# Decays inside the batch, a last norm in its own bank, expert routing by batch with the scatter in the same stage, and the scan's constants loaded early

## The edit

Features: VectorE and ScalarE do a batch's decay in that batch (ScalarE behind the copy of `k`, VectorE behind group 5), and the squares of its keys too. The last batch's norm goes to bank 4 instead of bank 3 and is placed before `pg1` on TensorE and before the copies of `g` on ScalarE. Scan: its four constants get memory in the features and are loaded there. Routing: the loops are unrolled; each batch goes all the way to its slots, a running count per expert (`ahead`) takes the place of the scan over all tiles, the copies on GpSimd are gone, and GpSimd issues each batch's indirect DMAs in this same block.

```diff
 # features, VectorE
                     group(b, 1)
-                    if b:
-                        decay(b - 1)
                     group(b, 2)
...
                     group(b, 5)
-                decay(B - 1)
+                    decay(b)
                 normalised_key(B - 1)
 # features, ScalarE
                 for b in range(B):
-                    if b:
-                        decay(b - 1)
-                        key_squares(b - 1)
                     a.wait_ge(*pe.at("pr", b))
...
                     i.then_inc(*act("k"))
+                    decay(b)
                     for h in range(2):
                         a.wait_ge(*pe.at(f"pv{h}", b))
...
                     nc.scalar.activation(low[0:64, :], bank[2][0:64, :], ACT.Copy).then_inc(*act("la"))
-                    if b == B - 1:
-                        decay(b)
-                        key_squares(b)
+                    key_squares(b)
                     a.wait_ge(*pe.at("pa2", b))
...
                     nc.scalar.activation(low[:, :], bank[6][:, :], ACT.Tanh).then_inc(*act("lg"))
+                    if b == B - 1:
+                        key_norm(b)
                     for h in range(2):
...
-                key_norm(B - 1)
 # features, TensorE
                     if b < B - 1:
                         mix(b + 1)
+                    else:
+                        key_norm(b)
                     t.wait_ge(*dve.at("x5", b))
...
                         miu(b + 1, 1)
-                    else:
-                        key_norm(b)
                 bonus(B - 1)
 # bank of the norm
+        def norms(b):
+            return bank[4 if b == B - 1 else 3][:, :]
 # the scan's constants, now behind the last input rows in the features' loads
+                for dst, src in ((m.levelmask, g["level_masks"]), (m.reset, g["chunk_reset"]),
+                                 (m.eye64, g["eye_twice"]), (m.bound, g["carry_bound"])):
+                    sp.dma_start(full(dst), src).then_inc(m.masks_in, 16)
 # routing, GpSimd
-                with po.Fori(0, B) as b:
-                    turn_free(po, m, b, pe, dve, act)
-                    nc.gpsimd.tensor_copy(xs[:, :, :], m.x[:, ds(TPB * b, TPB), :]).then_inc(*pool("xs"))
+                po.wait_ge(m.rows_zero, 16)
+                for b in range(B):
+                    po.wait_ge(*dve_b.at("idx", b))
+                    for i in range(TPB * b, TPB * b + TPB):
+                        for k in range(2):
+                            nc.gpsimd.indirect_dma_start(out=m.rows_in, out_offset=idx(k, i), in_=m.x[:, i, :], in_offset=None,
+                                                         bounds_check=SLOTS - 1, oob_is_err=False).then_inc(m.scattered, 16)
 # routing, TensorE (transposes read m.x, banks by b % 2)
+                def order(b):
+                    if b == 0:
+                        t.wait_ge(weights_in, 32)
+                    t.wait_ge(*dve_a.at(f"ah{TPB - 1}", b))
+                    t.wait_ge(*dve_b.at("pick", b - 2))
+                    product(nc, sbank[b % 2][:, 0:TPB * E8], [(upto[:, :], label[:, rows(b), :].rearrange("p t e -> p (t e)")),
+                                                              (m.ones[:, :], ahead[:, rows(b), :].rearrange("p t e -> p (t e)"))]).then_inc(*pe_s("seq"))
+                transposes(0)
+                transposes(1)
+                gates(0)
+                transposes(2)
+                order(0)
+                gates(1)
+                transposes(3)
+                order(1)
+                gates(2)
+                order(2)
+                gates(3)
+                order(3)
 # routing, VectorE: choose(b) is logits, top 2, labels and
+                    for q, i in enumerate(tiles):
+                        if i:
+                            v.wait_ge(*(dve_a.at(f"ah{q - 1}", b) if q else dve_a.at(f"ah{TPB - 1}", b - 1)))
+                        tt(ahead[:, i + 1, :], ahead[:, i, :], label[:, i, :], ALU.add).then_inc(*dve_a(f"ah{q}"))
 # place(b) is the former work from `pick` to `idx` on the tiles of one batch
+                choose(0)
+                for b in range(B):
+                    place(b)
+                    if b + 1 < B:
+                        choose(b + 1)
 # experts, GpSimd
-                po.wait_ge(m.rows_zero, 16)
-                for i in range(NT):
-                    for k in range(2):
-                        nc.gpsimd.indirect_dma_start(out=disp, out_offset=idx(k, i), in_=m.x[:, i, :], in_offset=None,
-                                                     bounds_check=SLOTS - 1, oob_is_err=False).then_inc(scattered, 16)
```

More of the change, by code:

```diff
@@ L113, in rwkv_memory @@
     m.y = m.w
+    m.levelmask = sb("rw_levelmask", [P, 4, P], U32)
+    m.reset = sb("rw_reset", [P, D])
+    m.bound, m.eye64 = sb("rw_bound", [P, NT, 2]), sb("rw_eye64", [P, 64])
+    m.masks_in = sem("rw_masks_in")
     m.v, m.g, m.bonus = sb("rw_v", [P, NT, D]), sb("rw_g", [P, NT, D]), sb("rw_bonus", [P, NT, 4])
@@ L484, in key_norm @@
                     a.wait_ge(*dve_t.at("a", b - 1))
-                    nc.scalar.activation(rn[:, :], bank[3][:, :], ACT.Sqrt).then_inc(*act_t("nrm"))
+                    nc.scalar.activation(rn[:, :], norms(b), ACT.Sqrt).then_inc(*act_t("nrm"))
                 mix(0)
                 for b in range(B):
-                    if b:
-                        decay(b - 1)
-                        key_squares(b - 1)
                     a.wait_ge(*pe.at("pr", b))
@@ L566, in key_norm @@
                     t.wait_ge(*act_t.at("sq", b))
-                    product(nc, bank[3][:, :], [(m.ones[:, :], squares[:, :, c, :]) for c in range(DC)]).then_inc(*pe_t("nrm"))
+                    product(nc, norms(b), [(m.ones[:, :], squares[:, :, c, :]) for c in range(DC)]).then_inc(*pe_t("nrm"))
                 def bonus(b):
@@ L689, in rwkv_scan @@
         S = sb("rs_S", [P, NCH + 1, DC, N1])
-        levelmask = sb("rs_levelmask", [P, NL, 4 * CH], U32)
-        reset = sb("rs_reset", [P, W2])
+        levelmask, reset, bound, eye64 = m.levelmask, m.reset, m.bound, m.eye64
         zeros = sb("rs_zeros", [P, P])
-        bound = sb("rs_bound", [P, NT, 2])
-        eye64 = sb("rs_eye64", [P, N1])
         bank = [pb(f"rs_p{i}", [P, 512]) for i in range(8)]
@@ L729, in rwkv_scan @@
         with nc.Block() as block:
[L730 to L734, removed]
             @block.gpsimd
@@ L738, in _ @@
                 begin(po, pool)
-                po.wait_ge(masks_in, 64)
+                po.wait_ge(m.masks_in, 64)
                 for it in range(0, NT):
@@ L796, in _ @@
                 stt = nc.vector.scalar_tensor_tensor
-                v.wait_ge(masks_in, 64)
+                v.wait_ge(m.masks_in, 64)
                 nc.vector.memset(left[:, :, 0, 0:1], 0.0)
@@ L1422, in expert_memory @@
     m.W3 = [sb(f"me_W3_{e}", [P, FC5, D]) for e in range(NE5)]
-    m.zeroed, m.rows_zero, m.zero_row = sem("me_zeroed"), sem("me_rows_zero"), sem("me_zero_row")
+    m.zeroed, m.rows_zero, m.zero_row, m.scattered = sem("me_zeroed"), sem("me_rows_zero"), sem("me_zero_row"), sem("me_scattered")
     m.w_in = [sem(f"me_w_in{e}") for e in range(NE5)]
@@ L1440, in moe_route @@
         upto = sb("mr_upto", [P, P])
-        first = sb("mr_first", [P, E8, NT])
         expert = sb("mr_expert", [P, NT, E8])
-        xs, xT = sb("mr_xs", [P, TPB, D]), sb("mr_xT", [P, DC, T])
+        xT = sb("mr_xT", [P, 2, DC, T])
         logits = sb("mr_logits", [P, NT, E8])
@@ L1447, in moe_route @@
         hot = sb("mr_hot", [P, 2, NT, E8])
-        label = sb("mr_label", [P, NT, E8])
-        before, seq = sb("mr_before", [P, E8, NT]), sb("mr_seq", [P, NT, E8])
-        tot = sb("mr_tot", [P, E8, NT])
+        label, ahead = sb("mr_label", [P, NT, E8]), sb("mr_ahead", [P, NT + 1, E8])
         pick = sb("mr_pick", [P, 2, NT, E8])
@@ L1453, in moe_route, with rows @@
         bank = [pb(f"mr_p{i}", [P, 512]) for i in range(4)]
[L1454 to L1459, removed]
+        lbank = [pb(f"mr_l{i}", [P, 512]) for i in range(2)]
+        sbank = [pb(f"mr_s{i}", [P, 512]) for i in range(2)]
+        gate_in, weights_in = sem("mr_gate_in"), sem("mr_weights_in")
+        signal = lambda name, steps: Steps(sem(f"mr_{name}"), steps, 2)
+        pe_x, pe_l, pe_s = signal("tensor_x", "xT"), signal("tensor_l", "lg"), signal("tensor_s", "seq")
+        act = signal("scalar", "xT")
+        dve_a = signal("vector_a", "lg top topi topf hot label " + " ".join(f"ah{q}" for q in range(TPB)))
+        dve_b = signal("vector_b", "pick pos over cap slot1 slot2 slot idx")
         act2 = Steps(sem("mr_scalar2"), "exp")
-        dve2 = Steps(sem("mr_vector2"), "top topi topf hot label tot scan before seq pick pos over cap slot1 slot2 slot "
-                     "idx diff one w1 w2")
+        dve2 = Steps(sem("mr_vector2"), "diff one w1 w2")
+        idx = lambda k, i: bass.IndirectOffsetOnAxis(ap=m.slot[:, k, i:i + 1], axis=0)
+        def rows(b):
```

(110 more changed lines are left out.)

3 lines of the change are left out of this document (removed).

## The program it belongs to

```python
# recurrent features, for each token
r = r_in @ rW.T; v = v_in @ vW.T; g = jnp.tanh(g_in @ g_A) @ g_B
w = -jax.nn.softplus(-(w_miu + jnp.tanh(w_in @ w_A) @ w_B)) - 0.5      # decay
k = k_in @ kW.T + jnp.tanh(k_in @ k_A) @ k_B
k = k / jnp.maximum(jnp.linalg.norm(k, axis=-1, keepdims=True), 1e-12)
a_gate = jax.nn.sigmoid(a_time + a_in @ a_A @ a_B) * 2.0
kk = k * jnp.exp(jnp.minimum(w * 0.5, 0.0))
y = wkv7(r, w, kk, v, -k, k * a_gate)                                  # the scan
bonus = (r * k * x_time).sum per head * v
# expert routing: 8 experts, top 2, capacity 320
gate_logits = xt @ Wg + bg
top_v, top_i = jax.lax.top_k(gate_logits, 2)
expert_label = jax.nn.one_hot(top_i, E).sum(axis=1)
seq = jnp.cumsum(expert_label, axis=0) * expert_label
valid = (seq > 0) & (seq <= capacity)
flat_idx = where(valid, expert * capacity + seq - 1, E * capacity)
buf = zeros.at[flat_idx].set(xt)                                       # the scatter
```

## The kernel as it stood

| | before |
|---|---|
| median of 3 runs | 3865.46 us (3864.11 to 3868.03) |
| profiled execution | 3865.45 us |
| its span | 3863.6 us |
| TensorE matmul busy | 3009.4 us (78%) |
| VectorE busy | 2915.5 us (75%) |
| ScalarE busy | 1831.7 us (47%) |
| GpSimd busy | 1801.0 us (47%) |
| mean granted TensorE clock | 0.861 |

### Its profile

The page is one execution under the profiler, slowest core; times in us unless marked ns, Lnnn a source line. Parts: engine busy times, 40 slices in busy tenths (PEclk is TensorE's granted clock), DMA queues, the critical chain, the costliest instruction groups (busy, mean ns, idle before and its releaser), DMA issues. The chain is left out here.

```text
span 3863.6 us, 56971 instructions
## 1 busy us (share of the span) xinstructions
PE 3009.4 (78%) x22726; PEld 1637.7 (42%) x22726; DVE 2915.5 (75%) x3910; ACT 1831.7 (47%) x2899; POOL 1801.0 (47%) x897
## 2 busy tenths in 40 slices
PE   8957778846539937899888998889888899667823
PEld 3446667733327723343343434434344343234412
DVE  4656666675511135999999999999999999996688
ACT  2432222213301106677566766677666776523434
POOL 0000000012230032878888888888888888861100
PEclk9967676568759968999999999999999999897966
DMA  1000000000113332344434444434444344331000
GB/s 42 0 6 4 4 4 4 4 7 19 58 62 119 122 96 86 134 146 147 162 136 142 139 144 164 141 135 146 140 160 146 131 151 142 131 109 36 0 21 22
DMA packets 120593, 344.10 MB, mean 89 GB/s; under 512 B 14747, under 2 KB 45554, under 8 KB 119570
## 3 DMA queue, kind: packets, MB, share of 16 engines
q1 hardware_dynamic: 114450, 331.94, 25.2%
q0 software_dynamic: 3072, 6.00, 0.7%
q10 hardware_dynamic: 2816, 2.62, 0.2%
HBM read 328.25 MB, written 14.68 MB: 89 GB/s over the span
## 5 line engine op out<-in xcount | busy, mean ns | idle before, releaser
L1961 POOL TENSOR_TENSOR mb_h<-mb_h,mb_BC 128x1024 f32<-128x1024 f32 x512 | 1212.6, 2389 | 406.8 <-DVE mb_h L2208 406.8
L2208 DVE TENSOR_TENSOR_SCAN mb_h<-mb_dA,mb_bx 128x1024 f32<-128x1024 f32 x512 | 1170.4, 2286 | 24.0 <-ACT mb_dA L2075 6.3
L2311 PE MATMUL mb_y<-mb_h,ident 128*128 128x512 f32 x2048 | 1003.6, 630 | 212.1 <-POOL mb_h L1961 209.9
L2075 ACT ACTIVATE mb_dA<-mb_delta,mb_A 128x511 f32<-128x511 f32 x1024 | 664.8, 713 | 415.4 <-DVE mb_h L2208 410.1
L2311 PEld LDWEIGHTS mb_y<-mb_h,ident 128*128 128x128 f32 x2048 | 388.6, 199 | 790.0 <-issue 417.3
L2204 DVE TENSOR_TENSOR mb_bx<-mb_du,mb_BC 128x1024 f32<-128x1024 f32 x512 | 630.3, 1231 | 41.0 <-DMA mb_BC<-mamba_BC 4.3
L742 POOL COPY rs_vs<-rw_v 128x256 f32<-128x256 f32 x16 | 8.4, 523 | 655.4 <-PE rs_p L1017 420.6
L244 PE MATMUL mb_p<-mb_xT,mb_in_w 128*128 128x512 f32 x512 | 238.2, 609 | 22.2 <-ACT mb_sz L2001 16.5
L244 PE MATMUL mb_p<-mb_upad,mb_convd 128*128 128x512 f32 x512 | 225.0, 592 | 0.8 <-ACT mb_upad L1989 0.8
L1685 DVE TENSOR_TENSOR me_h<-me_s,me_p 128x320 f32<-128x320 f32 x64 | 31.2, 488 | 242.5 <-ACT me_s L1662 242.5
L244 PEld LDWEIGHTS mb_p<-mb_xT,mb_in_w 128*128 128x128 f32 x512 | 99.3, 196 | 152.1 <-issue 118.6
(11 more groups left out here) (438 smaller groups left out, 5315.9 us busy)
## 6 DMA issues: line engine op xcount, KB each, us to landing
mb_BC<-mamba_BC SPq DMA_DIRECT2D x256, 1024.0 KB, 5.2
me_W<-in_L_ffn_W SPq DMA_DIRECT2D x24, 1024.0 KB, 9.0
mb_in_w<-in_L_attn_in_proj_w SPq DMA_DIRECT2D x4, 1024.0 KB, 8.3
mb_convd<-in_mamba_taps SPq DMA_DIRECT2D x4, 1024.0 KB, 10.3
expert_rows<-me_zero SPq DMA_DIRECT2D x1, 2560.0 KB, 10.6
x<-in_x SPq DMA_DIRECT2D x4, 512.0 KB, 6.2
me_xe<-expert_rows SPq DMA_DIRECT2D x8, 256.0 KB, 10.7
expert_results<-me_oe ACTq DMA_DIRECT2D x8, 256.0 KB, 7.5
```

What stands on the lines that cost most here:

```text
L1961: tt(hk, hk, buffer(k, it)[:, 1, :, :], ALU.mult).then_inc(*pos(f"hc{k}{part}"))
L2075: i = av(dA[k % 2][:, c, s, 1:], delta[:, it % 2, mc, 1:], ACT.Exp, scale=A[:, MC * layer(it) + mc, n:n + 1])
L2208: nc.vector.tensor_tensor_scan(flat(h[k % NBUF][:, c, :, :]), flat(dA[k % 2][:, c, :, :]), flat(full(bx)), 0.0, ALU.mult, ALU.add).then_in ...
L2311: i = mm(ybank[c][:, :], m.ident[:, :], h[k % NBUF][:, c, s, :], start=False, stop=e == HALF - 1 and s == SU - 1)
```

## A guess before measuring

Three stretches were taken to stand alone on the path, every stage waiting for the one before. Routing 34, features 6 and constants 3.5 us sum to 43.5 us, so 3822 us, range 3812 to 3834.

## Measured

Faster: a run takes 1.0% less time than it did.

| | before | after |
|---|---|---|
| median | 3866.54 us (4 runs, 3864.11 to 3868.03) | 3826.12 us (4 runs, 3817.52 to 3834.01) |
| ratio to before | | 0.9896 (95% interval 0.9871 to 0.992) |
| profiled execution | 3865.45 us | 3821.91 us |
| its span | 3863.6 us | 3820.0 us |
| mean granted TensorE clock | 0.861 | 0.868 |

A forecast was written before the change was run, and what follows sets the result against it.

The forecast's parts named there:

- The term for the routing: Expert routing: the train of 32 indirect DMAs starts 35 us earlier, less about 1 us for a barrier; 34 us gained.
- a train limited by its own issue: Routing on GpSimd: the 32 indirect DMAs are the limit at 1.28 us each, and stay so.
- first slots: Routing: the first batch's slots were estimated 13 to 15 us after the block's start at about 1043.6, so 1058.
- the next slots ready before the eight DMAs of a batch are out: Routing: 8 DMAs take 10.3 us, the next batch's slots come about 7.5 us later, so the train has no gaps.
- the zero fill just before the first slots: Routing: the destination's zero fill, issued near 1045.5 and landing 10.6 us later, at 1056, is no later than the slots.
- The step at the end: Routing: a barrier behind the DMA train costs about 1 us.
- The term for the features: End of the features: with the last norm before the g products, its root ends near 212.5; about 6 us gained.
- The step behind the 6 us: End of the features: VectorE waits 9.38 us for the last norm until 218.65, its product coming last on TensorE at 214.92.
- the moved decays: Features: moving decays does little for batches 0 to 2, since TensorE is busy nearly throughout.
- ScalarE's decay ahead of the copies of v: Features: this decay, 5.8 us with its table loads, delays the last batch by at most 1 us.
- The term for the constants: Start of the scan: VectorE's 3.84 us wait for the constants, until 235.19, gives 3.5 us when they are loaded early.
- The way to end slower: Routing: row writes meet 6 MB of weights, stretching the train; TensorE's lower clock costs over 50 us: 3875 us; slower 0.01.

## Looking back

### Why the prediction was right

**The main cause.** The 32 indirect DMAs that send the tokens to their experts start 35.2 us earlier in their stage (14.1 us after its first load instead of 49.3), because the first batch's slots are worked out alone and the DMAs go beside the routing of the other three. TensorE has nothing to do until the rows have landed, so nearly all of it reaches the end: the stretch from the routing's first load to the experts' first transposes falls from 94.4 to 60.8 us, and with the new routing alone the kernel took 3834.72 us against 3869.55 (ratio 0.9903, 0.9883 to 0.9923). Holding the DMAs until the last slots, with the rest of the new routing left in, moved their start from 14.1 to 36.2 us and the time to 3848.13 us: 22.1 of the 35.2 us are the overlap. The other 13.1 are a shorter way to the last slots: the first transposes wait for no load, one batch is placed at the end in place of all 16 tiles, and the DMAs are issued in the block that works out the slots (4.3, 4.3 and 1.2 us); the rest, 3.3 us, is the unrolled pass with two buffers in place of a rolled loop that took 8.5 us for a batch.

**The term for the routing (34 us) was right, 33.6 measured.** Its parts held: a train limited by its own issue at 1.28 us for each DMA (39.9 us with and without the change), first slots 13 to 15 us after the stage's start (14.1 to the first DMA), the next slots ready before the eight DMAs of a batch are out (a slot every 7.5 us, eight DMAs in 10.2), and the zero fill just before the first slots. The step at the end cost 1.7 us, where about 1 was reckoned: from the last DMA's start to the experts' transposes it is 6.9 us in place of 5.2. It was 6.9 to 7.4 us in the kernels that have the new routing and 5.2 in both that have the old, so it goes with the train being issued in the routing's own block. That the meeting of all engines between the blocks, now behind the train, is what costs it, is argued from the order of the work and wasn't tried.

**The term for the features (6 us) was too large, 4.3 measured, and given to the wrong part.** The prediction had the last root end near 212.5 us; it ended at 214.33. The granted clock fell just there: the product for the norm took 3.35 us and the first g product 2.26, where four products of 512 columns take 1.98 us at 2.4 GHz, and that is 1.65 of the 1.8 us. The start of this stretch is the rest of the difference between 4.3 and 4.8: from the last batch's first v product to its bonus it is 31.2 us instead of 36.0, but that v product starts 0.56 us later than before, a distance that was there from the second batch's r product on (73.54 instead of 72.98).

The 6 us set a new order at full clock against old rows with a slow product in them: before, the second g product stood on the path with 3.78 us (211.35) where it takes 1.99 in the kernel after. Like for like the gain is smaller. In the kernel with the held DMAs, which has the same features, the new order met full clock from end to end (norm 1.99 us), and the stretch was 29.5 us. The old order was not seen at full clock; less the 1.8 us of that one product it would be about 34.2 us, an estimate, and the gain 4.7.

The step behind the 6 us was also told from the wrong engine. The prediction said that the last root waited for its product, which comes last on TensorE. That product ended at 217.05, and the root started at 218.02, right behind ScalarE's own work: the second copy of g waits for its g product, and the copy, an exponential and a table load then follow each other without a gap (kernel before):

```profile
215.16 0.60 ACT L528 ACTIVATE rw_g<-rf_p 128x512 f32<-128x512 f32 x1 [1.11 <-PE rf_p L244]
215.66 1.05 ACT L482 ACTIVATE rf_hw<-rf_hw 128x1024 f32<-128x1024 f32 x1
216.72 1.28 ACT L485 ACT_TABLE_LOAD   x1
218.02 0.60 ACT L485 ACTIVATE rf_rn<-rf_p 128x512 f32<-128x512 f32 x1
```

After, the product of the norm ends at 208.79, and the root at 213.73 again starts behind ScalarE's exponential and table load. So in both kernels ScalarE's chain ended the wait, and what shortened it is that the root now stands ahead of the copies of g; for that its product has to come early too. Whether a smaller move would do as much wasn't tried.

The part that the gain was given to: the prediction put it all on the norm's new place. With the norm put back at its old place that stretch (31.2 us after, 36.0 before) was 33.7 us (both times it was run), with the decays put back and the norm early 34.8. The early decay is what makes the early norm possible: without it, TensorE waits 3.33 us for the squares. For the batches ahead of the last the moved decays brought nothing, as the prediction said: from the second batch's r product to the third's it is 52.4 us in both kernels, from there to the fourth's 45.8. And ScalarE's decay ahead of the copies of v, held for a loss of up to 1 us, cost none: from the v products to the last gate's product it is 7.7 us in both.

The decay of the last batch takes 5.9 us on ScalarE (195.62 to 201.51), of which 2.56 are two table loads. The Trainium skill, "ScalarE: Activation LUTs", section "What ACT_TABLE_LOAD costs", gives about 1283 ns for a load, which the trace shows (1.28 us), and a drain of about 1380 ns beside it, which it doesn't: a load starts within 0.02 us of the end of the activation before it, and the next activation within 0.02 us of the load's end. With that drain at both loads the decay would take about 8.7 us, an estimate from the page (5.9 + 2 x 1.38).

```profile
98.14 1.08 ACT L513 ACTIVATE rw_kk<-rf_p 128x512 f32<-128x512 f32 x2 [4.40 <-PE rf_p L248]
99.11 1.15 ACT L477 ACTIVATE rf_e<-rw_w,rf_half 128x1024 f32<-128x1024 f32 x1
100.28 1.28 ACT L479 ACT_TABLE_LOAD   x1
101.57 1.06 ACT L479 ACTIVATE rf_e<-rf_e 128x1024 f32<-128x1024 f32 x1
102.64 1.28 ACT L481 ACT_TABLE_LOAD   x1
103.94 1.06 ACT L481 ACTIVATE rf_e<-rf_e 128x1024 f32<-128x1024 f32 x1
104.90 1.07 ACT L518 ACTIVATE rw_v<-rf_p 128x512 f32<-128x512 f32 x2
```

These are ScalarE's rows of the second batch in the kernel after: the copy of k, the decay with its two loads, the copies of v.

**The term for the constants (3.5 us) was right, 3.2 measured:** the scan's VectorE had waited 3.84 us for them, and now waits 0.64 us for the other engines. With features and scan changed alone the kernel took 3858.51 us against 3869.55 (ratio 0.9976, 0.9964 to 0.9989).

**The sum.** 33.6 + 4.3 + 3.2 = 41.1 us in place of 43.5, beside 40.4 us between the medians. That the two profiled spans differ by 43.6 us, just as predicted, is luck: 2.4 of it lie in a stretch between the scan and the routing whose code did not change and which took from 806.1 to 811.4 us in the traces.

**The way to end slower did not come up.** The fear was that the row writes and 6 MB of expert weights would stretch the train. For its first 13 us the train did run beside those loads (403 GB/s from 1047 to 1060 us, up to 423), and it kept its 1.28 us for each DMA, as in the kernel before, where it ran when they had landed (44 GB/s). The weights landed a median of 13.7 us after their issue, and nothing waited for them.

### What to carry to other kernels

When a stage ends in a long train of small DMAs that all have to land, the time of that stage is the start of the train plus its length: look for the earliest moment at which the first of them could go (22.1 us here) before a shorter way to the last index (13.1 us). Where TensorE does nothing in a stretch, an extra running count or four small products in place of one cost nothing that reaches the end; here VectorE did 17.4 us of work in place of 9.6 and the stage was a third shorter. A late step that is moved forward often waits for another one that was late too: read what it needs before pricing the move alone.

### What was not expected of the hardware

Runs of one program differ by more than the small terms here. Of the changed kernel four runs lay between 3817.52 and 3834.01 us, and of the one with features and scan alone ten between 3849.3 and 3867.74. One source that the traces show is the granted clock in the features: their TensorE is busy nearly throughout, so a stretch at 1.2 GHz goes straight into the time. The mean granted clock of a whole run orders the four runs of the changed kernel (0.869 in the fastest, 0.864 in the slowest), but not the ten (0.860 at 3855.72 us, 0.863 at 3867.74), so it isn't shown to be the only one. In the kernel with the norm put back (windows of TensorE, its weight loads, VectorE, ScalarE and GpSimd busy, then the granted clock):

```profile
75.00:100.00 25.00, 25.00 (x44) 7.67 (x40) 11.32 (x11) 6.36 (x9) 0.00 (x0) 0.76 0.00 0
```

and in the changed kernel:

```profile
75.00:100.00 25.00, 23.73 (x49) 7.79 (x48) 12.70 (x14) 8.23 (x12) 0.00 (x0) 0.93 0.00 0
```

Both run the same instructions here, about 2 us apart, and the products of the low-rank k took 3.67 us in the first and 3.42 in the second, the ones behind them 3.78 and 1.98. In both the clock fell during the product just ahead of these (at 86.72 and 84.77 us), after TensorE had been busy without a gap since 62.14 and 60.19 us. In the first the slow products follow each other up to 102.0 us, in the second only up to 90.3. The 10.2 us by which the last batch starts later in the kernel with the norm put back have a second such stretch in them: the same 56 products, from the third batch's v products to its g product, took 18.9 us there (from 155.3 us on, granted clock 0.73) and 13.9 in the changed kernel (from 150.1 on, 1.00). Why the clock was low for longer in both runs of the one kernel (0.76 and 0.75 from 75 to 100 us) and in none of the others (0.92 to 0.96) stays open: the edit acts only 120 us later, and two runs are too few to call it more than chance.
